# Softmax denominators of a fused attention gate: one-column matmuls in place of GpSimd additions

### What is the reference?

```python
x_norm = (x - mu) * jax.lax.rsqrt(var + EPS)
x_flat = x_norm.reshape(B, C, H * W)
correlation = jnp.einsum('bcn,bcm->bnm', x_flat, x_flat)
attn = jax.nn.softmax(correlation, axis=-1)
context = jnp.einsum('bcm,bnm->bcn', x_flat, attn).reshape(B, C, H, W)
s = jnp.mean(context + x, axis=(2, 3))
h = jax.nn.relu(s @ w1.T + b1)
cw = jax.nn.sigmoid(h @ w2.T + b2)
out = x + gamma * (context * cw[:, :, None, None])
```

### What does the change do?

GpSimd no longer adds the exponents. Behind the context matmuls of a tile TensorE now runs eight matmuls with the tile's `eh_ring` and `el_ring` blocks (128 x 128) as weights and one column of ones (`zones`, fp16) as data; each pair gives a column of partition sums in the PSUM bank `ZB`. At the end of a block VectorE adds these columns (`tensor_reduce`) and goes on as before. That bank is taken from the scores, which rotate through three banks all the time. The 24 low parts that GpSimd made are made by VectorE. The sums of the weights, which need the same bank, come earlier, and the spread of the reciprocals goes to the context's own bank.

```diff
-        bank = k % RING if own0 is None else (k - own0) % (RING - 1)
+        bank = k % BANKS
...
-            def low_part(v):
-                wait_apart(pool, (e_done, v + 1), (pv_done, v - RING + 1))
-                nc.gpsimd.tensor_tensor(el_ring[:, v % RING, :], e_ring[:, v % RING, :], eh_ring[:, v % RING, :],
-                                        ALU.subtract).then_inc(el_pool, 1)
-            def add_sums(tile):
-                wait_apart(pool, (e_done, tile.v + 1), (z_done, tile.v + 1))
-                to = zsum[:, cols(tile.blk)]
-                nc.gpsimd.tensor_tensor(to, to, e_ring[:, tile.v % RING, :], ALU.add).then_inc(z_done, 1)
...
                 if v >= RING:
-                    act.wait_ge(*low_known(v - RING))
-                    act.wait_ge(z_done, v - RING + 2)
+                    act.wait_ge(el_done, v - RING + 1)
...
             def own_sums(i):
-                dve.wait_ge(zs_done, i + 1)
-                nc.vector.reciprocal(rz[:], ps[:, side_bank(i), 0:TPB]).then_inc(rchain, 1)
+                dve.wait_ge(pv_done, by_blk[i][-1] + 1)
+                n = i * PARTS * TPB
+                nc.vector.tensor_reduce(zr[:], ps[:, ZB, n:n + PARTS * TPB].rearrange("p (x b) -> p b x", b=TPB), AX.X, ALU.add
+                                        ).then_inc(z_read, 1)
+                dve.wait_ge(z_read, i + 1)
+                nc.vector.reciprocal(rz[:], zr[:]).then_inc(rchain, 1)
...
-                waiting = tile.v if tile is not None and tile.v not in pool_low else None
+                waiting = tile.v if tile is not None else None
...
             def context(tile):
-                pe.wait_ge(*low_known(tile.v))
+                pe.wait_ge(el_done, tile.v + 1)
                 if tile.first and tile.acc >= 2:
                     pe.wait_ge(acc_done, tile.acc - 1)
+                if tile.first and tile.acc >= OWN_ACC0 + 2:
+                    pe.wait_ge(cn_done, CH * (tile.acc - OWN_ACC0 - 1))
...
-                last.then_inc(pv_done, 1)
-            def gather_sums(i):
-                pe.wait_ge(z_done, by_v[-1].v + 2 - (QB - 1 - i) * TPB)
...
+                if tile.k > W_AT - LAG:
+                    pe.wait_ge(wp_done, 2)
+                if tile.k > O_AT - LAG:
                     pe.wait_ge(gchain, 1)
                     pe.wait_ge(xsum_done, 1)
-                for t in range(TPB):
-                    last = nc.tensor.matmul(ps[:, side_bank(i), t:t + 1], zsum[:, i * BLK + t * P:i * BLK + (t + 1) * P], zones[:],
-                                            start=True, stop=True)
-                last.then_inc(zs_done, 1)
+                if tile.k >= OWN0 + TPB:
+                    pe.wait_ge(z_read, tile.blk)
+                for b in range(TPB):
+                    at = z_col[tile.v] + b
+                    for c in (eh_ring, el_ring):
+                        last = nc.tensor.matmul(ps[:, ZB, at:at + 1], c[:, tile.v % RING, b * P:(b + 1) * P], zones[:],
+                                                start=(c is eh_ring), stop=(c is el_ring))
+                last.then_inc(pv_done, 1)
...
-                if k == OWN0 + 1:
+                if k == W_AT:
                     weight_columns()
-                if k == OWN0 + TPB:
+                if k == O_AT:
                     other_sums()
-                if after >= TPB and after % TPB == 0:
-                    gather_sums(after // TPB - 1)
-                if after >= TPB and after % TPB == 2:
+                if after >= TPB and after % TPB == 1:
                     spread_sums(after // TPB - 1)
```

More of the change, by code:

```diff
@@ L20 @@
 RING = 4
+BANKS = 3
 EXPONENTS = 2
@@ L26 @@
 ZS = ES + 12
+Z_DOWN = 12
 VAR_SAFE = 1e-3
@@ L61, in tile_order @@
     holds = {}
-    own0 = None
     def add(kind, row, blk, t, pv=False, first=False, last=False, kept=(), taken=(), pair=None):
@@ L115, in tile_order @@
             accs.append(i)
-    own0 = len(tiles)
     for i in range(QB):
@@ L154, in attention_gate_kernel @@
     W_LAG = PER_GROUP + 1
-    pool_low = [tile.v for tile in by_v if tile.o is not None and tile.o >= 2 * PER_GROUP and tile.t == GROUP - 1]
+    CAST0 = PAIR0 + W_LAG + 1
+    W_AT = CAST0 + NB + 3
+    O_AT = W_AT + 3
+    HT = NT // 2
+    by_blk = {b: [tile.v for tile in by_v if tile.blk == b] for b in range(QB)}
+    PARTS = len(by_blk[0])
+    z_col = {v: b * PARTS * TPB + n * TPB for b, vs in by_blk.items() for n, v in enumerate(vs)}
     def column(row):
@@ L183, in attention_gate_kernel @@
         weight = sb("weight", [P, N], F32)
-        zsum = sb("zsum", [P, NQ], F32)
         shift = sb("shift", [P, NQ], F16)
@@ L203, in attention_gate_kernel @@
         ones16 = sb("ones16", [P, 1], F16)
-        zones = sb("zones", [P, 1], F32)
+        zones = sb("zones", [P, 1], F16)
         stats = sb("stats", [P, NT, 6], F32)
@@ L225, in attention_gate_kernel @@
         rz_row = sb("rz_row", [P, 2, GROUP], F32)
+        zr = sb("zr", [P, TPB], F32)
         rz = sb("rz", [P, TPB], F32)
@@ L249, in attention_gate_kernel, with wide_bank @@
         ps = ctx.enter_context(nc.psum_tensor("ps", [P, 8, BLK], F32))
-        ACC = RING
-        SIDE = RING - 1
+        ZB = BANKS
+        ACC = BANKS + 1
         SUM_BANK, MIN_BANK = 7, 6
-        W_COL, H_COL, Z_COL = TPB, TPB + NT, TPB + NT + 1
-        def side_bank(i):
-            return SIDE if i < QB - 1 else 1
+        O_COL = (PARTS - TPB) * TPB
+        W_COL = PARTS * TPB + O_COL
+        H_COL, Z_COL = 0, 1
+        assert PARTS * TPB * QB == BLK and 3 * CH <= TPB * TPB
+        def wide_bank(i):
+            return acc_bank(OWN_ACC0 + i) if i < QB - 1 else 0
         def acc_bank(n):
@@ L304, in attention_gate_kernel @@
         el_done = sem("el_done")
-        el_pool = sem("el_pool")
-        z_done = sem("z_done")
         pv_done = sem("pv_done")
@@ L311, in attention_gate_kernel @@
         w_done = sem("w_done")
-        zs_done = sem("zs_done")
+        z_read = sem("z_read")
         rz_done = sem("rz_done")
@@ L340, in normalised, with w_cols @@
             return (norm_act, i + 1) if i < 2 else (norm_done, i - 1)
-        def low_known(v):
-            of_pool = sum(u <= v for u in pool_low)
-            return (el_pool, of_pool) if v in pool_low else (el_done, v + 1 - of_pool)
+        def w_cols(h):
+            return slice(W_COL + h * PARTS * TPB, W_COL + h * PARTS * TPB + HT)
         def wait_apart(eng, *waits):
@@ L393, in _ @@
             nc.gpsimd.memset(ones16[:], 1.0).then_inc(consts, 1)
-            nc.gpsimd.memset(zones[:], float(2.0 ** -ZS)).then_inc(consts, 1)
+            nc.gpsimd.memset(zones[:], float(2.0 ** -Z_DOWN)).then_inc(consts, 1)
             pool.wait_ge(consts, 5)
@@ L409, in low_transposed @@
                                         ).then_inc(xTl_done, 1)
-            def low_part(v):
-                wait_apart(pool, (e_done, v + 1), (pv_done, v - RING + 1))
-                nc.gpsimd.tensor_tensor(el_ring[:, v % RING, :], e_ring[:, v % RING, :], eh_ring[:, v % RING, :],
-                                        ALU.subtract).then_inc(el_pool, 1)
-            def add_sums(tile):
-                wait_apart(pool, (e_done, tile.v + 1), (z_done, tile.v + 1))
-                to = zsum[:, cols(tile.blk)]
-                nc.gpsimd.tensor_tensor(to, to, e_ring[:, tile.v % RING, :], ALU.add).then_inc(z_done, 1)
-            nc.gpsimd.memset(zsum[:], 0.0).then_inc(z_done, 1)
             power(0)
@@ L433, in _ @@
                     low_transposed(place[tile.row])
[L434 to L437, removed]
             wait_apart(pool, (y_ld[QB - 1], 16))
@@ L560, in _ @@
                     keep_rows(tile)
-                if 0 <= tile.k - (OWN0 - 2 * NB) < NB:
-                    high_weight(tile.k - (OWN0 - 2 * NB))
-                if tile.k == OWN0 + 2:
+                if 0 <= tile.k - CAST0 < NB:
+                    high_weight(tile.k - CAST0)
+                if tile.k == W_AT:
                     act.wait_ge(wcol_ps, 1)
-                    nc.scalar.copy(w_pair[:, :, 0], ps[:, SIDE, W_COL:W_COL + NT]).then_inc(wh_done, 1)
+                    for h in range(2):
+                        nc.scalar.copy(w_pair[:, h * HT:(h + 1) * HT, 0], ps[:, ZB, w_cols(h)]).then_inc(wh_done, 1)
             act.wait_ge(h_ps, 1)
-            nc.scalar.activation(hid[:], ps[0:R, SIDE, H_COL:H_COL + 1], ACT.Relu, bias=b1c[:], scale=1.0 / N
+            nc.scalar.activation(hid[:], ps[0:R, ZB, H_COL:H_COL + 1], ACT.Relu, bias=b1c[:], scale=1.0 / N
                                  ).then_inc(hid_done, 1)
@@ L570, in _ @@
             for k in range(CH):
-                nc.scalar.activation(ez[:, k:k + 1], ps[:, SIDE, Z_COL + k:Z_COL + k + 1], ACT.Exp, bias=nb2[:, k:k + 1],
+                nc.scalar.activation(ez[:, k:k + 1], ps[:, ZB, Z_COL + k:Z_COL + k + 1], ACT.Exp, bias=nb2[:, k:k + 1],
                                      scale=-1.0).then_inc(ez_done, 1)
@@ L756, in own_sums @@
             def own_sums(i):
```

(73 more changed lines are left out.)

### Where does the old version spend its time?

The page is one execution under the profiler, slowest core; times in us unless marked ns, Lnnn a source line. Parts: engine busy times, 40 slices in busy tenths (PEclk is TensorE's granted clock), DMA queues, the critical chain, the costliest instruction groups (busy, mean ns, idle before and its releaser), DMA issues.

```text
span 490.5 us, 7076 instructions; the slowest of 8 cores (485.1 to 490.5 us)
## 1 busy us (share of the span) xinstructions
PE 422.2 (86%) x2250; PEld 209.0 (43%) x2250; DVE 443.7 (90%) x606; ACT 293.3 (60%) x634; POOL 247.3 (50%) x177
## 2 busy tenths in 40 slices
PE   4958779999998988979888879978799998899960
PEld 0214334544444444434444434434354554576640
DVE  3956996999999999999999999999999999649975
ACT  1618668767677676766757576554666766425411
POOL 3516454425464554646455464545686656425422
PEclk9979889999999999999999999999999999779995
DMA  7400000000000000000000000000130000000004
GB/s 221 132 3 0 3 0 1 0 3 0 0 2 1 1 0 1 1 1 1 0 2 0 2 0 3 0 1 0 46 128 1 0 0 2 2 2 1 0 1 171
DMA packets 3623, 9.01 MB, mean 18 GB/s; under 512 B 1088, under 2 KB 1152, under 8 KB 3584
## 3 DMA queue, kind: packets, MB, share of 16 engines
q1 hardware_dynamic: 3584, 8.52, 5.4%
HBM read 6.42 MB, written 2.10 MB: 17 GB/s over the span
## 4 chain that ended last, share of the span: by engine, by line
DVE 46%; PE 36%; issue 12%; ACT 3%; DMA 1%; DVEq 0%; POOL 0%; ACTq 0%
DVE weight L753 17%; PE ps L944 16%; PE ps L913 15%; DVE el_ring L721 8%; DVE cacc L733 6%; DVE t_ring L713 5%; DVE keep L621 2%; DVE stats L593 2%; DVE xl L635 1%; DMA store<-xt 1%; ACT e_ring L542 1%; DVE store L849 1%; ACT store L518 1%; DVE weight L751 1%; PE ps L926 1%
## 5 line engine op out<-in xcount | busy, mean ns | idle before, releaser
L422 POOL TENSOR_TENSOR zsum<-zsum,e_ring 128x512 f32<-128x512 f32 x128 | 184.5, 1441 | 205.3 <-ACT e_ring L542 201.4
L753 DVE SCALAR_TENSOR_TENSOR weight<-store,rz_row,weight 128x512 f32<-128x512 f32 x120 | 136.0, 1133 | 0.8
L913 PE MATMUL ps<-xh 128*128 128x512 f16 (+3 forms) x288 | 107.4, 373 | 28.2 <-ACT store L518 22.2
L518 ACT ACTIVATE store<-ps,nbias 128x512 f32<-128x512 f32 x128 | 87.2, 682 | 58.7 <-DVE weight L753 56.4
L721 DVE TENSOR_TENSOR el_ring<-e_ring,eh_ring 128x512 f16<-128x512 f32 x104 | 106.9, 1028 | 6.8 <-ACT e_ring L542 6.4
L944 PE MATMUL ps<-eh_ring,xTh 128*128 128x512 f16 x256 | 99.1, 387 | 9.8 <-DVE el_ring L721 9.7
L913 PE MATMUL ps<-xh,xl 128*128 128x512 f16 (+3 forms) x288 | 107.4, 373 | 0.0
L913 PE MATMUL ps<-xl,xh 128*128 128x512 f16 (+3 forms) x288 | 107.4, 373 | 0.0
L538 ACT ACTIVATE eh_ring<-t_ring 128x512 f16<-128x512 f32 x128 | 80.5, 629 | 43.5 <-DVE t_ring L713 34.4
L713 DVE SCALAR_TENSOR_TENSOR t_ring<-ps,shift 128x512 f32<-128x512 f32 x128 | 87.0, 682 | 19.2 <-PE ps L918 11.4
L944 PE MATMUL ps<-eh_ring,xTl 128*128 128x512 f16 x256 | 98.8, 386 | 0.0
(11 more groups left out here) (96 smaller groups left out, 337.4 us busy)
## 6 DMA issues: line engine op xcount, KB each, us to landing
store<-xt SPq DMA_DIRECT2D x8, 512.0 KB, 10.2
store<-xq SPq DMA_DIRECT2D x4, 512.0 KB, 7.6
out<-store SPq DMA_DIRECT2D x6, 256.0 KB, 2.3
out<-store SPq DMA_DIRECT2D x1, 512.0 KB, 2.9
w1T<-w1t SPq DMA_DIRECT2D x1, 64.0 KB, 12.2
w2T<-w2t SPq DMA_DIRECT2D x1, 64.0 KB, 11.7
b1c<-b SPq DMA_DIRECT2D x1, 0.2 KB, 11.2
b2c<-b SPq DMA_DIRECT2D x1, 1.0 KB, 10.8
```

The source lines that it names most:

```text
L422: nc.gpsimd.tensor_tensor(to, to, e_ring[:, tile.v % RING, :], ALU.add).then_inc(z_done, 1)
L518: nc.scalar.activation(store[:, tile.o % EXP_SLOTS, :], ps[:, tile.bank, :], ACT.Exp, bias=nbias[:, n:n + 1], scale=float(2.0 ** (-2 * XS) ...
L753: nc.vector.scalar_tensor_tensor(to, frm, rz_row[:, g % 2, tile.t:tile.t + 1], to, ALU.mult, ALU.add).then_inc(w_done, 1)
L913: last = nc.tensor.matmul(ps[:, slot, new:], a[:, k, m:m + P], c[:, k, n:n + BLK - new], start=(k == 0 and a is xh and c is xh), stop=(k = ...
```

### What were the times without the change?

| what | value |
|---|---|
| time, median of 3 runs | 490.32 us (490.14 to 490.56) |
| span of the profiled execution, slowest core | 490.5 us |
| spans of the eight cores | 485.1 to 490.5 us |
| TensorE matmul busy | 422.2 us (86%), 2250 matmuls |
| VectorE busy | 443.7 us (90%) |
| ScalarE busy | 293.3 us (60%) |
| GpSimd busy | 247.3 us (50%) |
| VectorE, `weight` additions (L753) | 120, mean 1133 ns |
| VectorE, low parts (L721) | 104, mean 1028 ns |
| GpSimd, low parts (L414) | 24, mean 1429 ns |
| GpSimd, additions to `zsum` (L422) | 128, mean 1441 ns |
| chain that ended last | VectorE 46%, TensorE 36%, issue 12%, ScalarE 3% |

### What was expected?

TensorE was to replace VectorE as the bound; 8 to 10 us gained up to 330 us, about 2 lost behind and perhaps 2 regained late summed to 490 - 8, so 482 us, range 473 to 491.

### Faster or slower?

Run time went up by 1.0%.

The changed kernel takes 496.18 us (median; before, in the same runs, 490.44 us): 1.0103 times as long, with a 95% interval of 1.0084 to 1.0123. It is slower by 1.0%, not faster. The span of its slowest core is 494.1 us, and the median span of the eight cores rose from 487.3 to 492.7 us. A few runs, one of the changed kernel at 531.0 us among them, fell in a slower state of the chip; ratios leave them out, and they move the medians given here by at most 0.3 us.

The account below looks back on a forecast made before the run.

Parts of the forecast that it names:

- the other side: Whole kernel: three score banks and contexts awaiting weight sums keep about half TensorE's idle time, 498 us; slower 0.15.
- A gain of 8 us: Whole kernel: the sum of the forecast's stage gains and losses, put as 490 - 8.
- A silent GpSimd takes about 65 us of work off VectorE: VectorE: weight additions give back 47 us and low parts 35; 24 extra low parts cost 17; about 65 us less.
- VectorE then no longer sets the time, TensorE does: Where the change acts: VectorE, about 65 us lighter, stops being the bound and TensorE becomes it.
- Eight columns cost a tile 0.2 us, all of them 26 us: TensorE: 1024 one-column matmuls, 25 ns apart, eight per tile, cost 0.2 us a tile and about 26 us in all.
- The stage up to 330 us gains 8 to 10 us: From 60 to 330 us: each 100 us falls to 96 at best, worth 8 to 10 us over the stage.
- The late stage comes out even: After 330 us: pairs behind lose about 2 us; the late stage, with TensorE partly idle, gives perhaps 2 back.
- Start and end stay as they are: Start and end of the kernel: claimed to stay unchanged, with no time gained or lost.

### Why was the prediction wrong?

The forecast was 482 us, in a range of 473 to 491; the kernel took 496.18 us. The main cause is the fourth PSUM bank. The change takes it from the scores, and the forecast put that at nothing: start and end were to stay as they are, and three banks stood only in the account of the other side. But in the old kernel with GpSimd silent (its additions left out, the denominators a constant), going to three banks cost 20.5 us. The relief from GpSimd was worth 43.5 us, and the eight one-column matmuls for each tile, with what came beside them, cost 28.9 us; together that is 5.8 us too much. A gain of 8 us with 26 us paid for columns means a relief of 34 us, so the relief came out 9.5 us larger than forecast and hid part of the bank's price. With the bank given back to the fourth tile of the start alone, the changed kernel took 489.0 us: 0.37% less than the kernel before and inside the range, though 7 us above the forecast.

| step, one part after the other | time, us | difference |
|---|---|---|
| kernel before | 490.37 | |
| GpSimd silent, its 24 low parts on VectorE | 446.83 | -43.5 |
| scores in three banks as well | 467.33 | +20.5 |
| the columns, the shared bank, the moved sums: the whole change | 496.18 | +28.9 |

The parts were timed in three sets of runs, whose kernel before took 490.37 to 491.07 us. By stage, from the profiled executions (us):

| stage | before | silent, four banks | silent, three banks | the change |
|---|---|---|---|---|
| to the first context matmul | 42.8 | 42.0 | 51.1 | 51.1 |
| to the first accumulating weight addition | 48.3 | 40.9 | 47.1 | 48.3 |
| to the last weight addition | 259.4 | 227.5 | 233.0 | 243.9 |
| to the last context matmuls | 122.1 | 116.2 | 116.0 | 132.0 |
| to the end | 17.9 | 18.5 | 18.6 | 18.8 |

Point by point:

1. *A silent GpSimd takes about 65 us of work off VectorE.* Right: its busy time fell by 73.7 us, with 24 low parts more to do. The weight addition, which reads two SBUF arrays, went from 1133 to 745 ns and the low part from 1028 to 692 ns, while the shift subtraction, which reads PSUM and one SBUF array, stayed at 682 to 688 ns. In the trace before, the 62 weight additions beside which no GpSimd addition or low part ran took 736 to 753 ns, the other 58 took 1548 ns on average. Nor was it that others waited for GpSimd's results: the only wait of another engine that this trace puts down to its additions is one of 0.6 us. The Trainium skill, page "SBUF — State Buffer", section "Who interferes with whom", says that a VectorE instruction with two SBUF inputs contends with a GpSimd instruction that reads SBUF, and one with a single SBUF input outside certain modes does not; the means of these three instructions agree.
2. *VectorE then no longer sets the time, TensorE does.* Right: in the chain of work that ended last the shares went from VectorE 46% and TensorE 36% to 12% and 74%.
3. *Eight columns cost a tile 0.2 us, all of them 26 us.* Right: 0.21 us a tile, 1024 x 26 ns = 26.6 us; with half of them left out the kernel took 485.31 us, 10.9 us less, and 14.2 us less by the median of its cores, against 13.3 us by this price. The Trainium skill, page "TensorE: Matmul & The Clock Gate", section "Back-to-back issue gap", gives an issue floor of about 25 ns for matmuls of up to 64 columns, and the 26 ns here agree with it.
4. *The stage up to 330 us gains 8 to 10 us.* Too small. The stage of the weight additions fell by 15.5 us, from 259.4 to 243.9. TensorE's busy share was taken for its work. But back to back its 512-column matmuls start 0.216 us apart and each is shown for 0.38 us, so an idle gap of up to 0.16 us behind one shows as busy. With GpSimd silent, four banks and no columns the stage takes 227.5 us, and the same matmuls show 226.0 busy us where they showed 232.1 before: about 6 of those were waits.
5. *The late stage comes out even.* Wrong by 10 us: it rose from 122.1 to 132.0 us. Relief gives back 5.9 us there (116.2 with GpSimd silent), but 389 more matmuls at 26 ns are 10.1 us, and TensorE stood 5.2 us before columns until VectorE had read the bank that they share. The trace of the changed kernel gives this idle time before the column matmuls, by what ended it (us, times):

```profile
  DVE zr L750: 5.2, 3
  DVE w_pair L809: 1.0, 2
```

6. *Start and end stay as they are.* This is the step that turned the sign. The end nearly did (17.9 and 18.8 us); the start grew by 8.3 us. The diff changes the bank rule for all tiles, and the first four tiles need four banks at once: the fourth waited 5.35 us for VectorE, the sums behind it started 5.3 us late and the minimum came 6.3 us late. TensorE was idle for 4.9 us more up to the first context matmul. The other 3.4 us are busy time, for it also ran longer at the lower of its two clock levels, 1.2 GHz. The matmuls from 48.6 to 52.8 us start 0.43 us apart instead of 0.216, and the granted clock up to the first context is 0.82 against 0.92. Three banks in the old kernel alone cost 10.0 us.
7. *The other side: three banks and waits for the weight sums cost about as much as the relief gives, 498 us.* The number came within 2 us, and a slower kernel had a chance of 0.15, but the agreement is in good part luck. Half of TensorE's idle time did not stay alive: in the stage of the weight additions it fell from 27.3 to 3.1 us. The waits for the weight sums are under 1 us (second row above, which holds the weight load and the matmul: 0.75 and 0.26 us). Three banks cost the start, and with VectorE quick they also cost 11.7 us in the two stages behind it: 6.2 us in the early one, of which 5.1 us are longer busy time of the same matmuls at a granted clock of 0.90 instead of 1.00, and 5.5 us in the stage of the weight additions, where TensorE waits until ScalarE has read a bank. In the old kernel, bound by VectorE, the same stages did not lengthen (48.1 and 259.8 us against 48.3 and 259.4).

What stays open: the split of the 28.9 us was read from the traces (columns about 26 us less the idle time that they fill, the wait for the shared bank 5.2 us), not tried apart. By the last two columns of the table, 1.2 us of it fall in the early stage, 10.9 in the stage of the weight additions and 16.0 in the late stage. That the waits for banks bring the lower clock in the early stage is read from their order in time, and was not tried apart either.

### What carries over to other kernels?

When a buffer is taken from a ring, walk the whole program with the smaller ring, the prologue first: a startup that just fits the old depth turns into a wait in the middle of an engine's queue, and here nothing later gave it back. Price the loss of a buffer against the engine that bounds the kernel after the change, not before: here the fourth bank was worth nothing in the long stage while VectorE was the bound and 5.5 us as soon as it was not. And to learn what one engine costs another, silence it: leaving GpSimd's additions out showed 43.5 us at once, which no sum of busy times had.

### What was not expected of the hardware?

GpSimd's additions, which no chain showed (0% of the chain before), held VectorE up by 0.39 us in each of 120 weight additions and 0.34 us in each low part on average, and leaving them out, with GpSimd's 24 low parts moved to VectorE, was worth 43.5 of 490 us. Of the 20.5 us that the fourth bank then cost, 8.7 us are not waits: they are the same matmuls of the start and the early stage at a lower granted clock (0.82 instead of 0.92, and 0.90 instead of 1.00). A matmul of one column with a fresh 128 x 128 fp16 weight block costs no more than 26 ns in a row of them.
